# Two-layer mixture kernel: GpSimd's subtractions held back twice, the fetch of rows numbered and turned earlier, the last slot tile moved into an up product, results loaded back by pairs

## What was changed

- GpSimd waits before the low part of weight piece (1, 4) until VectorE has written the four `gate_rows` tiles, and, ahead of piece (1, 8), until VectorE has written its two `norm` tiles.
- TensorE turns the `norm` tiles of half 1 (`transpose_tokens(N11)`, step 19) behind that step's down product instead of ahead of it.
- VectorE does `invert` at the start of step 23 instead of at its end; weight piece (2, 7) is prepared at step 22 instead of 23; TensorE turns the first fetched tile ahead of step 24's down product instead of behind it.
- The second product of the last slot tile stands between the two halves of step 25's up product instead of behind it, and its copy out of PSUM ahead of the step's silu. From step 25 on, the rounding and the low part of a step follow at once instead of one step later.
- The results are loaded back in four transfers of 256 KB, two tiles of tokens each (SyncE has tiles 0 and 1, ScalarE 2 and 3), instead of two of 512 KB, one for each of a token's two experts; VectorE finishes the first pair of tiles before the second.

```diff
@@ -111,7 +111,7 @@
 SPLIT_AT = {1: ((0, 4), (0, 5)), 2: ((0, 6),), 3: ((0, 7),)}
 SPLIT_AT |= {q: ((1, c),) for c, q in enumerate((6, 8, 10, 12))}
 SPLIT_AT |= {B2: ((1, 4), (1, 5), (1, 6)), B2 + 1: ((1, 7), (1, 8)), B2 + 2: ((1, 9), (1, 10)), B2 + 3: ((2, 0),)}
-SPLIT_AT |= {B2 + 4: ((2, 1), (2, 2)), B2 + 5: ((2, 3), (2, 4)), B2 + 6: ((2, 5), (2, 6)), B2 + 7: ((2, 7),)}
+SPLIT_AT |= {B2 + 4: ((2, 1), (2, 2)), B2 + 5: ((2, 3), (2, 4)), B2 + 6: ((2, 5), (2, 6), (2, 7))}
 ORDER = [(0, c) for c in range(FIRST_PIECES)] + [p for q in sorted(SPLIT_AT) for p in SPLIT_AT[q]]
 VECTOR_LO = ((0, 0), (0, 5), (0, 6), (0, 7))
 
@@ -358,7 +358,8 @@
 
             for s in range(YS):
                 sp.wait_ge(y_out[s], 16 * landings(YS, s))
-            sp.dma_start(y_in[:, 0, :, :], y_v[0, :, :, :]).then_inc(back_in[0], 16)
+            for j in range(2):
+                sp.dma_start(y_in[:, j, 0:2, :], y_v[j, :, 0:2, :]).then_inc(back_in[0], 16)
             for pair in (2, 3, 0, 1):
                 sp.wait_ge(out_ready, (pair + 2) % 4 + 1)
                 tiles = slice(2 * pair, 2 * pair + 2)
@@ -440,9 +441,14 @@
                     inverse_deviation(N10)
                     scaled_mean(N10)
                 for piece in SPLIT_AT.get(q, ()):
+                    if piece == (1, 4):
+
+                        pool.wait_ge(gate_rows_done, 2 + HT)
                     if piece == (1, 8):
                         inverse_deviation(N11)
                         scaled_mean(N11)
+
+                        pool.wait_ge(norm_done, sum(DVE_TILES))
                     if by_dma(piece):
                         add_weights(piece)
                     elif piece not in VECTOR_LO:
@@ -560,13 +566,14 @@
                 if q == SPLIT:
                     a_round(SLOTS - 1)
                     y_copy(SLOTS - 2)
+                    y_copy(SLOTS - 1)
                 if q is not None:
                     act_e.wait_ge(up_done, q + 1)
                     if q >= BUFFERS:
                         act_e.wait_ge(act_done, q - BUFFERS + 1)
                     nc.scalar.activation(silu[:, q % BUFFERS, :], z_banks(q)[0][:], ACT.Silu).then_inc(silu_done, 1)
-                    if q == SPLIT:
-                        y_copy(SLOTS - 1)
+                    if q >= SPLIT:
+                        round_act(q)
                     if q == 7:
                         tokens_hi(N01)
                     if q == 13:
@@ -580,7 +587,7 @@
                     if j == 0:
                         g_round(1)
                 before_q = item(n - 1, "D")
-                if before_q is not None and before_q != LAST1:
+                if before_q is not None and before_q != LAST1 and before_q < SPLIT:
                     round_act(before_q)
                 if q == LAST1:
 
@@ -622,7 +629,8 @@
                     g_round(fetched_at(n))
             for s in range(YS):
                 act_e.wait_ge(y_out[s], 16 * landings(YS, s))
-            act_e.dma_start(y_in[:, 1, :, :], y_v[1, :, :, :]).then_inc(back_in[1], 16)
+            for j in range(2):
+                act_e.dma_start(y_in[:, j, 2:4, :], y_v[j, :, 2:4, :]).then_inc(back_in[1], 16)
 
         @block.vector
         def _(dve):
@@ -810,6 +818,8 @@
                 before_q = item(n - 1, "D")
                 if q == SPLIT:
                     a_low(SLOTS - 1)
+                if q == 23:
+                    invert()
                 if q is not None and vector_gates(q):
                     dve.wait_ge(up_done, q + 1)
                     bank = z_banks(q)[STEPS[q][0]]
@@ -841,6 +851,8 @@
                         dve.wait_ge(gated_done, gated_no(q))
                         factors = gated[:, q % BUFFERS, :], z_banks(q)[0][:]
                     nc.vector.tensor_tensor(act_place(q), *factors, ALU.mult).then_inc(act_done, 1)
+                    if q >= SPLIT:
+                        act_low(q)
                     if q == 0:
                         variances(N01, tiles_of(1))
                     for piece in SPLIT_AT.get(q, ()):
@@ -877,8 +889,6 @@
                 if q == 21:
                     dve.wait_ge(consts_h_in, 16)
                     place()
-                if q == 23:
-                    invert()
                 if j is not None and j >= 1:
                     a_low(j - 1)
                 if fetched_at(n) is not None:
@@ -887,16 +897,17 @@
                     probabilities(1)
 
 
-            for j in range(2):
-                dve.wait_ge(back_in[j], 16)
-                for t in tiles_of(1):
-                    src = x2_sb if j == 0 else out_sb
-                    last = nc.vector.scalar_tensor_tensor(out_sb[:, t, :], y_in[:, j, t - HT, :], prob[:, 1, j, t - HT:t - HT + 1],
-                                                          src[:, t, :], ALU.mult, ALU.add)
-                    if j == 1 and t % 2:
-                        last.then_inc(out_ready, 1)
-                if j == 0:
-                    link(last)
+            for pair in range(2):
+                dve.wait_ge(back_in[pair], 32)
+                for j in range(2):
+                    for i in (2 * pair, 2 * pair + 1):
+                        t = HT + i
+                        src = x2_sb if j == 0 else out_sb
+                        last = nc.vector.scalar_tensor_tensor(out_sb[:, t, :], y_in[:, j, i, :], prob[:, 1, j, i:i + 1],
+                                                              src[:, t, :], ALU.mult, ALU.add)
+                    if j == 0:
+                        link(last)
+                last.then_inc(out_ready, 1)
             for i in range(2):
                 if i == 0:
                     dve.wait_ge(last_first_bank, 1)
@@ -994,6 +1005,9 @@
 
                     pe.wait_ge(act_done, q - 1)
                 for m, bank in enumerate(z_banks(q)):
+                    if q == SPLIT and m == 1:
+
+                        down2(SLOTS - 1)
                     def product(w, tokens, k, **flags):
                         cols = slice((m * KD + k) * P, (m * KD + k + 1) * P)
                         return nc.tensor.matmul(bank[:], w[b][:, c, cols], tokens[:, h, k, :], **flags)
@@ -1118,8 +1132,6 @@
                     down2(SLOTS - 2)
                 if q is not None:
                     up(q)
-                if q == SPLIT:
-                    down2(SLOTS - 1)
                 if j is not None:
                     if j == 0:
 
@@ -1139,28 +1151,29 @@
                     route_scores()
                 if q == B2:
                     transpose_scores()
-                if q == 19:
-                    pe.wait_ge(x2_done, 4)
-                    transpose_tokens(N11)
                 if q == 20:
                     scores_half1()
                 if q == 21:
                     count()
                 if q == 23:
                     invert()
+                if n == SPLIT - 1:
+                    load_places()
+                    transpose_rows(0)
                 for d in downs_at(n):
                     down(d)
                 if q == B2:
                     transpose_gates(2, y[0][0])
+                if q == 19:
+                    pe.wait_ge(x2_done, 4)
+                    transpose_tokens(N11)
                 if q == 3:
                     transpose_gates(1, y[1][1])
                 if j is not None and j >= 1:
                     transpose_act(j - 1)
                 if j is not None and j >= 2:
                     down2(j - 2)
-                if n == SPLIT - 1:
-                    load_places()
-                if fetched_at(n) is not None:
+                if n >= SPLIT and fetched_at(n) is not None:
                     transpose_rows(fetched_at(n))
```

## The computation

```python
x = x + xattn(layernorm(x), token_ids, ctx, ctx, ctx)   # expert of a token: id // 3125; silu(h Wg) * (h Wu), then Wd
x = x + ffn(layernorm(x), Wg, W1, W2, W3)               # softmax over the two best of eight router scores
```

## The kernel as it stood

| what | before |
|---|---|
| time, median of three runs | 163.34 us (162.96 to 163.71) |
| the profiled execution's own time | 163.17 us |
| its span | 161.4 us |
| TensorE matmul busy | 144.7 us (90%) |
| VectorE busy | 105.3 us (65%) |
| ScalarE busy | 82.3 us (51%) |
| GpSimd busy | 88.7 us (55%) |
| chain that ended last | PE 53%, DVE 23%, issue 7%, DMA 7%, ACT 4%, POOL 3% |
| granted TensorE clock, mean | 0.95 |

### One profiled run, no edit

One profiled execution on the slowest core, in us unless ns is written; L12 is line 12 of the kernel. 1 busy time (PEld: TensorE's weight loads), 2 busy tenths in 40 slices (PEclk: granted clock), 3 DMA queues, 4 the chain that ended last, 5 costly groups with the idle time before them and its releaser, 6 DMA issues.

```text
span 161.4 us, 2824 instructions
## 1 busy us (share of the span) xinstructions
PE 144.7 (90%) x875; PEld 126.2 (78%) x875; DVE 105.3 (65%) x289; ACT 82.3 (51%) x175; POOL 88.7 (55%) x88
## 2 busy tenths in 40 slices
PE   7989999999999998964999999569999999999560
PEld 2467989989988897744998888469999999977550
DVE  0889785746957687997335898424457666533682
ACT  3397777656176544781643775232355655532400
POOL 0677946897459309679304333777457775462000
PEclk9999999999999999996599999987999999999876
DMA  3976641203303002513755678543302421100436
GB/s 110 342 272 202 198 123 72 83 23 97 97 0 87 13 4 82 178 65 83 260 115 134 133 126 130 114 114 91 108 35 56 108 70 65 39 30 0 143 136 241
DMA packets 8797, 17.67 MB, mean 110 GB/s; under 512 B 1773, under 2 KB 2030, under 8 KB 8784
## 3 DMA queue, kind: packets, MB, share of 16 engines
q1 hardware_dynamic: 5616, 11.34, 21.8%
q0 software_dynamic: 2592, 5.12, 15.0%
q10 hardware_dynamic: 576, 1.05, 1.8%
HBM read 14.88 MB, written 3.54 MB: 114 GB/s over the span
## 4 chain that ended last, share of the span: by engine, by line
PE 53%; DVE 23%; issue 7%; DMA 7%; ACT 4%; POOL 3%; DVEq 0%; ACTq 0%; POOLq 0%
PE z L999 17%; PE y L1027 13%; PE z L1072 3%; PE z L1074 3%; PE z L1073 3%; DVE stats L640 3%; DVE act L843 2%; PE y L1059 2%; DMA raw<-h_rows,from_row 2%; PE y L923 2%; DVE norm L666 2%; ACT act_hi L504 2%; DMA x_sb<-x_dram 2%; DVE act_lo L778 2%; DVE x_sb L678 2%
## 5 line engine op out<-in xcount | busy, mean ns | idle before, releaser
L1027 PE MATMUL y<-w_hi,act_lo 128*128 128x256 f32 x108 | 33.3, 308 | 2.0 <-DVE act_lo L778 1.9
L1027 PE MATMUL y<-w_hi,act_hi 128*128 128x256 f32 x108 | 32.3, 299 | 0.0
L1027 PE MATMUL y<-w_lo,act_hi 128*128 128x256 f32 x108 | 32.2, 298 | 0.0
L372 POOL TENSOR_TENSOR w_lo<-raw,w_hi 128x768 fp32r<-128x768 f32 (+1 forms) x15 | 25.2, 1697 | 10.6 <-ACT w_hi L472 9.1
L999 PE MATMUL z<-hT_hi,w_hi 128*128 128x512 f32 x76 | 30.4, 401 | 0.5 <-ACT hT_hi L484 0.5
L999 PE MATMUL z<-hT_hi,w_lo 128*128 128x512 f32 x76 | 30.1, 396 | 0.0
L567 ACT ACTIVATE silu<-z 128x512 f32<-128x512 f32 x27 | 16.2, 599 | 26.4 <-PE z L999 22.7
L1027 PEld LDWEIGHTS y<-w_hi,act_lo 128*128 128x128 f32 x108 | 22.4, 207 | 3.5 <-DVE act_lo L778 2.3
L434 POOL TENSOR_TENSOR gated<-silu,gate 128x512 f32<-128x512 f32 x15 | 19.8, 1327 | 7.1 <-ACT silu L567 7.0
L999 PE MATMUL z<-hT_lo,w_hi 128*128 128x512 f32 x76 | 23.6, 392 | 0.0
L1027 PEld LDWEIGHTS y<-w_lo,act_hi 128*128 128x128 f32 x108 | 22.5, 208 | 0.5
(11 more groups left out here) (123 smaller groups left out, 284.4 us busy)
## 6 DMA issues: line engine op xcount, KB each, us to landing
raw<-weights_dram SPq DMA_DIRECT2D x11, 384.0 KB, 3.1
raw<-weights_dram SPq DMA_DIRECT2D x16, 256.0 KB, 3.1
w_lo<-weights_dram POOLq DMA_DIRECT2D x8, 256.0 KB, 4.7
x_sb<-x_dram SPq DMA_DIRECT2D x4, 256.0 KB, 4.5
out_dram<-x_sb SPq DMA_DIRECT2D x4, 256.0 KB, 2.4
h_rows<-norm ACTq DMA_DIRECT2D x2, 256.0 KB, 3.7
raw<-y_rows SPq DMA_DIRECT2D x1, 512.0 KB, 3.2
raw<-y_rows ACTq DMA_DIRECT2D x1, 512.0 KB, 3.1
```

The costliest lines, as they stand in the source:

```text
L372: nc.gpsimd.tensor_tensor(part_of(w_lo, piece), raw_piece(piece), part_of(w_hi, piece).bitcast(F32), ALU.subtract).then_inc(w_lo_pool, 1)
L1027: last = nc.tensor.matmul(o, a[:, q % BUFFERS, cols], w[b][:, c, wd], start=(first and j == 0), stop=(c == CHUNKS[b] - 1 and j == 2), skip ...
```

## Measured

Faster: a run takes 6.2% less time than it did.

| | before | after |
|---|---|---|
| time, median | 163.05 us (162.11 to 164.16, 10 runs) | 152.87 us (152.27 to 155.07, 10 runs) |
| ratio after to before | | 0.9385, 95% interval 0.934 to 0.943 |
| the profiled execution's own time | as above | 154.59 us |
| its span | as above | 152.8 us |
| granted TensorE clock, mean | as above | 0.975 |

The kernel is 10.2 us faster. The executions of the kernel after fall into two groups, with spans of 150.5 to 151.1 us at a mean clock of about 0.99 and of 152.2 to 153.2 us at about 0.976, and the profiled one is of the longer group.

A forecast was written before the change was run, and what follows sets the result against it. TensorE bounds the kernel nearly everywhere, so its standing, slow clock and the tail count. Norm 6.2, fetch 1.9 plus 0.7 and tail 0.8 sum to 9.6 us, giving 153.7, taken as 154.0, between 152.2 and 156.6.

The forecast's parts named there:

- Norm of half 1: TensorE's 3.6 us wait for two norm tiles goes, plus slow clock behind it and 0.4 at the gate rows: about 6.2 us.
- nothing in between would give it back: After the norm tiles of half 1, TensorE is busy without a gap up to 97 us, so the gain stays.
- Fetch: First gather starts about 2.2 us sooner, down product covers the rounding: about 1.9 us, plus some 0.7 of slow clock.
- Tail: At the end, ScalarE's last rounding, ahead of the second load, comes about 1 us sooner: about 0.8 us.
- hand-overs: Whole kernel: some hand-over will cost a little, so 154.0 us is taken instead of the summed 153.7.
- The way to the other side: GpSimd's held-back low parts reach raw-piece ring and last up products late, TensorE stands, end at 165 us; slower: 0.02.

## Afterwards

### Why the prediction was right, and by what path

The forecast was 154.0 us, between 152.2 and 156.6; the kernel takes 152.87.

The main cause of the gain is that GpSimd's subtractions no longer stop VectorE's norm tiles. With nothing but GpSimd's two waits put into the kernel before, the tiles went from 1,885 to 416 ns at worst and the time from 162.86 to 158.07 us; with TensorE's order changed as well, it was 156.72 us. With TensorE's order alone changed the tiles stayed as slow, and three of four runs took 162.4 to 162.6 us; the fourth took 159.67, so what the order gains alone is open.

- **Norm of half 1, forecast 6.2 us (3.6 of standing, 2.2 of slow clock behind it, 0.4 at the gate rows): right in place and size.** GpSimd's waits and TensorE's order together gave 5.9 us by the medians and 6.2 by the ratio. In the traces the stretch between the end of step 19's up product and the start of step 20's went from 8.3 to 2.3 us: the wait of 3.6 us is gone, the down product there runs in 1.44 us instead of 2.56 (full clock instead of half), and the next up product in 2.78 instead of 3.22. That nothing in between would give it back held too: TensorE waits for no other engine from there to 95 us, and step 24's up product starts 6.7 us sooner. The trace does show a blocked VectorE instruction further on (2.19 us instead of 0.69), but nobody on the path waits for it. The Trainium skill, page "SBUF — State Buffer", section "Who interferes with whom", describes such a lock: a VectorE copy or tensor_scalar that uses two ports, or a VectorE operation with both inputs in SBUF beside GpSimd's reads, and a GpSimd operation exclude each other, and the later one waits for the end of the whole instruction. This case's traces agree: the two norm tiles took 1,560 and 1,885 ns beside subtractions of about 1.8 us each, and about 410 with GpSimd held back.

- **Fetch, forecast 2.6 us (1.9 for an earlier start and a covered rounding, 0.7 for the clock): near in size, partly by luck.** With the fetch part alone (earlier numbering, the last weight piece a step earlier, the first tile turned ahead of the down product) the kernel before took 160.63 us against 162.86: 2.2 us, with an interval of 1.6 each way. The gather was forecast to start 2.2 us sooner and did start 2.0 sooner, counted from step 24's up product (0.24 us behind its start instead of 2.24). It was not foreseen that it would then take 4.4 to 4.75 us to land instead of 3.83, so TensorE's wait for it did not shrink: 1.8 us with the fetch part alone and 2.1 in the kernel after, against 1.8. In the trace with the fetch part alone, the first slot's product follows the start of step 24's up product after 6.4 us instead of 7.8, which is 1.4 us and not 1.9. From there to step 25's up product it takes 35.1 us instead of 36.7, which is 1.6 us and not 0.7: behind the wait the clock held at 1.00, where before it was 0.78 and 0.65 for six microseconds. The two misses offset each other in the sum. Turning the tile early gained nothing that could be measured: with it turned behind the down product again, the kernel after took 152.88 us.

- **Tail, forecast 0.8 us: in the trace right, in the times too small to show alone.** From step 25's up product to the end there are 17.4 us after instead of 18.2. With only the changes from step 25 on (last slot tile inside the up product, rounding at once, loads by pairs) the kernel before took 162.31 against 162.86 us, ratio 0.9975 with an interval from 0.993 to 1.0019. As forecast, ScalarE's last rounding starts 1.0 us sooner (7.6 us behind the start of step 25's up product instead of 8.6), its load still ends last, and so the scatter, 1.4 us earlier, counts for little.

- **The 0.3 us taken off for hand-overs had the wrong sign.** The three parts measured alone add up to 5.9 + 2.2 + 0.55 = 8.7 us; together they gave 10.2. The rest, 1.5 us, was not isolated, and the intervals of the parts (about 0.7 us each way for the tail, 1.6 for the fetch) could hold it. The traces point at the fetch. Between the starts of the up products of steps 24 and 25 there are 44.4 us before, 45.5 with the norm part (GpSimd's waits and TensorE's order) alone, 41.5 with the fetch part alone, 43.4 after, and 41.6 in the kernel after with the tile turned behind the down product. So in this stretch the fetch part saves 2.9 us on the kernel before, and 2.1 to 3.9 once the norm part is in. With only the norm part in, the clock behind the wait for the gather was 0.50 and 0.58 of full speed for six microseconds, while in the kernel before it was 0.78 and 0.65. These are single profiles, at mean clocks from 0.95 to 0.992, so it stays open.

- **The way to the other side did not come.** Held-back low parts were to arrive late at the last up products. After, TensorE has no wait for a weight in the whole stretch from 55 us to the end.

### What to carry to other kernels

Look at the spread of one line's durations, not at its mean. Here two tiles took 1,560 and 1,885 ns where their twins took 410, and each ended about 0.15 us behind the end of one of GpSimd's subtractions: they were waiting, though the profile counts that as busy. When two engines get in each other's way like this, let the one with slack wait: two waits in GpSimd's list were worth 4.8 us here, and TensorE never waited for the subtractions that they held back. And price a stall of TensorE with the half-speed work behind it: the stretch with 3.6 us of standing shrank by 6.0.

### What the runs showed of the hardware that was not expected

- The first gather took longer where it starts earlier, behind three accumulating weight transfers in a row: its instruction took 1.63 us on GpSimd in all three kernels with the earlier fetch (at 98.63, 92.34 and 92.27 us), and 1.15 in the ones without it (at 101.04 us before). The time from issue to landing was 4.4 to 4.75 us against 3.7 to 3.9. VectorE's work beside it differs too: with the fetch part alone it runs a subtraction from 98.55 us and a product behind it, while before it stands idle from 100.4 to 101.7 us. Which of the two makes the difference was not tried.
- The same two waits of TensorE did not always cost the same clock. With only the norm part in, 1.8 and 1.2 us of standing were followed by six microseconds at 0.50 and 0.58; in the kernel before the same waits were followed by 0.78 and 0.65, and with the fetch part alone a wait of 1.8 us was followed by a down product at full speed (1.43 us). In the kernel after, a wait of 2.1 us was followed by one of 2.56 us. Each is one profile.
